# Graph attention on one core: an extra bf16 matmul behind each visit, and one-hots made four at a time

**Trace summary.** How to read it: one execution, slowest core, us unless ns; L and a number is a source line. 1 busy time by engine, 2 the same in 40 slices (tenths; PEclk the granted TensorE clock), 3 DMA queues, 4 the chain that set the end, 5 groups by cost and what they waited for, 6 DMA issues and landing times.

```text
span 6481.0 us, 165241 instructions
## 1 busy us (share of the span) xinstructions
PE 4197.5 (65%) x20857; PEld 3585.4 (55%) x20858; DVE 3577.5 (55%) x13807; ACT 1924.7 (30%) x6115; POOL 4578.4 (71%) x4824
## 2 busy tenths in 40 slices
PE   7788778888886535656655556653666655556655
PEld 7777777777775424444444444543444444444444
DVE  4455554555556735555555555573555555555557
ACT  2333443344433312222222222221222222222224
POOL 5677777777777277777777777727777777777772
PEclk6566675666655655555555555565555555555555
DMA  7444444444443122222223222212222223222232
GB/s 203 125 132 133 138 145 127 132 135 135 133 126 101 55 80 82 81 81 81 81 81 90 86 81 81 82 54 80 81 81 81 81 81 89 87 81 81 81 88 59
DMA packets 301567, 633.97 MB, mean 98 GB/s; under 512 B 124785, under 2 KB 175633, under 8 KB 300977
## 3 DMA queue, kind: packets, MB, share of 16 engines
q0 software_dynamic: 154064, 315.68, 18.5%
q1 hardware_dynamic: 85609, 201.68, 9.2%
q10 hardware_dynamic: 61304, 111.49, 5.4%
HBM read 604.92 MB, written 23.54 MB: 97 GB/s over the span
## 4 chain that ended last, share of the span: by engine, by line
POOL 44%; PE 27%; issue 19%; DVE 6%; ACT 1%; DMA 1%; DVEq 1%; ACTq 0%; POOLq 0%; SPq 0%
POOL ring L541 44%; PE bank L742 11%; PE bank L621 7%; PE bank L630 5%; PE bank L685 2%; ACT ring L982 1%; DVE hot L1326 1%; DVE nodes L1082 1%; DVE nodes L1321 0%; DVE stats L1090 0%; DMA tnat<-tcol 0%; DVEq L1321 0%; DVE hbuf L1135 0%; DVE ring L1292 0%; DVE bmax L1271 0%
## 5 line engine op out<-in xcount | busy, mean ns | idle before, releaser
L541 POOL DMA_INDIRECT ring<-table,ixs x4783 | 4545.4, 950 | 1756.1 <-issue 1666.6
L742 PE MATMUL bank<-ring,hot 128*128 (+1 forms) x9672 | 2632.9, 440 | 514.6 <-DVE hot L1326 254.4
L742 PEld LDWEIGHTS bank<-ring,hot 128*128 128x128 f32 x9672 | 2154.6, 313 | 745.8 <-issue 710.7
L1321 DVE TENSOR_TENSOR nodes<-nodes,bank 128x134 f32 x4836 | 1425.1, 295 | 1379.6 <-PE bank L742 965.8
L982 ACT ACTIVATE ring<-ring,wcol (+1 forms) x4836 | 1452.7, 388 | 149.7 <-DVE ring L1292 136.9
L1326 DVE TENSOR_SCALAR hot<-iota_row,rdcol 128x128 f32<-128x128 f32 x4836 | 1379.3, 305 | 68.8 <-issue 34.6
L970 ACT ACTIVATE wrow<-diff 62x128 f32<-62x128 f32 x81 | 25.0, 309 | 3335.3 <-DVE diff L1280 3279.3
L685 PE MATMUL bank<-dsplit,hot_t 128*128 x4836 | 683.1, 183 | 329.9 <-issue 84.8
L685 PEld LDWEIGHTS bank<-dsplit,hot_t 128*128 128x128 bf16 x4836 | 531.3, 118 | 604.8 <-issue 529.0
L697 PE MATMUL bank<-ident,scol 128*62 128x128 f32 (+1 forms) x81 | 31.8, 393 | 908.8 <-DVE scol L1239 908.8
L621 PEld LDWEIGHTS bank<-vcol,eat 128*128 128x128 f32 (+1 forms) x3136 | 593.0, 281 | 6.2 <-issue 5.7
(11 more groups left out here) (201 smaller groups left out, 1462.1 us busy)
## 6 DMA issues: line engine op xcount, KB each, us to landing
rdall<-rdrows SPq DMA_DIRECT2D x158, 992.0 KB
ring<-table SPq DMA_DIRECT2D x6400, 0.5 KB
ea<-in_edge_attr ACTq DMA_DIRECT2D x197, 512.0 KB
ring<-table,ixs POOLq DMA_INDIRECT x4783
traw<-tnat SPq DMA_DIRECT2D x1488, 1.5 KB
table<-hbuf SPq DMA_DIRECT2D x36, 256.0 KB, 2.3
strow<-struct SPq DMA_DIRECT2D x80, 77.5 KB
tirow<-tirows SPq DMA_DIRECT2D x54, 93.0 KB
```

Source lines behind the costliest of these rows:

```text
L541: p.indirect_dma_start(ring[:, h * G + k, 0:ROW], None, table, bass.IndirectOffsetOnAxis(ixs[:, h, k:k + 1], 0))\
L742: t.matmul(visit_sum(u), hot[:, u % 8, :], ring[:, bass.ds(h * G + q * HG + u, 1), :], start=True, stop=True)\
L1321: v.tensor_tensor(own, own, visit_sum(u), ALU.add)\
```

**Old kernel.**

- time, median of 3 (lowest to highest): 6492.57 us (6491.95 to 6498.44)
- profiled execution, its time and its span: 6482.78 us, 6481.0 us
- mean granted TensorE clock: 0.546 of full speed
- PE busy: 4197.5 us (65%)
- DVE busy: 3577.5 us (55%)
- ACT busy: 1924.7 us (30%)
- POOL busy: 4578.4 us (71%)
- chain that ended last: POOL 44%, PE 27%, issue 19%, DVE 6%
- gathers, L541: 4783, mean 950 ns
- one-hots, L1326: 4836, mean 305 ns

**Reference program.**

```python
def layer(h_in, p):
    Wl, asl, adl, Wel, ael, bl, gl, bel = p
    h = h_in @ Wl
    a = (h @ asl)[src_f] + (h @ adl)[dst_f] + ea_f @ (Wel @ ael)
    a = jnp.where(a > 0, a, 0.2 * a)
    m = jax.ops.segment_max(a, dst_f, num_segments=n)
    ea = jnp.exp(a - m[dst_f])
    denom = jax.ops.segment_sum(ea, dst_f, num_segments=n)
    alpha = ea / denom[dst_f]
    out = jax.ops.segment_sum(h[src_f] * alpha[:, None], dst_f, num_segments=n) + bl
    mu = jnp.mean(out, axis=-1, keepdims=True)
    var = jnp.var(out, axis=-1, keepdims=True)
    out = (out - mu) * jax.lax.rsqrt(var + 1e-05) * gl + bel
    return (out, None)
h, _ = jax.lax.scan(layer, x, (W, att_src, att_dst, W_e, att_edge, bias, ln_gamma, ln_beta))
```

**Change tried.** Two things. Behind each visit's matmul, in layer 0 and in the last two units of every layer, TensorE does one more matmul: the bf16 identity against the same identity repeated three times, 384 columns, into bank 0, which nobody reads. And VectorE makes the one-hots of a batch in one `tensor_tensor` of up to 128 x 512 elements instead of four `tensor_scalar`s of 128 x 128; TensorE waits for them once a batch.

```diff
                             for u in range(b0, b0 + n):
                                 gv = (g * 2 + q) * HG + u
-                                pe.wait_ge(s["hot_made"], gv + 1)
+                                if u == b0:
+                                    pe.wait_ge(s["hot_made"], (g * 2 + q) * NBT + bi + 1)
                                 pe.wait_ge(s["weighted"], gv + 1)
...
                                 t.matmul(visit_sum(u), hot[:, u % 8, :],
                                          ring[:, bass.ds(h * G + q * HG + u, 1), :], start=True, stop=True)\
                                     .then_inc(s["summed"], 1)
+                                if isinstance(l, int) or not picks:
+                                    t.matmul(banks[0][:, 0:3 * P], identb[:, :],
+                                             identb[:, :].unsqueeze(1).broadcast_to([P, 3, P]), start=True, stop=True)
...
-                        def one_hot(u):
-
-                            v.tensor_scalar(hot[:, u % 8, :], iota_row[:, :],
-                                            rdcol[:, bass.ds(first + q * HG + u, 1)], None, ALU.is_equal)\
-                                .then_inc(s["hot_made"], 1)
-                        for u in range(LEAD):
-                            one_hot(u)
+                        def one_hots(bi):
+
+                            b0, n = BATCH[bi]
+                            v.tensor_tensor(hot[:, b0 % 8:b0 % 8 + n, :], iota_row[:, :].unsqueeze(1).broadcast_to([P, n, P]),
+                                            rdcol[:, bass.ds(first + q * HG + b0, n)].unsqueeze(2).broadcast_to([P, n, P]),
+                                            ALU.is_equal).then_inc(s["hot_made"], 1)
+                        one_hots(0)
                         for bi, (b0, n) in enumerate(BATCH):
                             for u in range(b0, b0 + n):
-                                if u + LEAD < HG:
-                                    one_hot(u + LEAD)
                                 if u >= 2:
                                     accumulate(u - 2)
+                                if u == b0 + 1 and bi + 1 < NBT:
+                                    one_hots(bi + 1)
```

**Forecast.** Gathers were taken to bound layers 1 and 2, and a late TensorE to delay layer 0; about 45 us there and 15 to 20 us in the last units made about -60 us, so 6435 us, range 6395 to 6600.

**Effect.** Run time stayed within half a per cent, up by 0.44%.

The changed kernel takes 6503.43 us (median of 20 runs, 6491.0 to 6509.89), the kernel before 6478.26 us (median of 20): a ratio of 1.0044, 95% interval 1.0031 to 1.0056. It is slower, by some 25 us. The profiled execution after is the fastest of its 20 (6491.0 us, span 6489.3 us), that of before (6482.78 us) lies above its median, so the two profiles differ by only 8.2 us.

The account below looks back on a forecast made before the run.

Parts of the forecast that it names:

- nothing of the change could show in layers 1 and 2 except at their ends: Layers 1 and 2: gathers set the pace, 62 visits needing at least 77.5 us, so no gain or loss except at the ends.
- four one-hots in one instruction only free VectorE a little: VectorE: joined one-hots free it a little, which counts only in the last units; no separate size given.
- the price of a gather: GpSimd's gathers: each takes 950 ns, with 0.30 us before the next.
- The sum: Whole kernel: all gains together about -60 us, giving 6435 us.
- the case worked out for a slower kernel: Clock stays mostly low: batch 4.53 + 1.4 us, superblock 105 us, kernel about 6740 us; chance of slower 0.33.
- The clock: TensorE, layer 0: added dense work may bring 2.4 GHz soon after each chain and hold it; before, it stays low though busy.
- The price of the extra matmul: TensorE, each visit: about 0.35 us at the low clock, 0.17 at the high; a batch then takes 3.3 to 3.9 us.
- The gain in layer 0: Layer 0: superblocks fall under 77.5 us, and about 45 of GpSimd's 56 us of waits for freed slots come back.
- The last units: Last units, 186 visits: from TensorE's 0.55 to 0.6 us a visit to VectorE's about 0.48, some 15 to 20 us in all.

**Why the prediction was wrong.**

The forecast was 6435 us, a gain of 60 us; the kernel became slower by 25.

**The main cause: the one-hot made for four visits at once delays the gathers that set the pace.** VectorE now compares two SBUF inputs in an instruction of 670 ns. A gather that starts 0.05 us or more after it did can't end before 0.82 us after the one-hot's end, where it takes 0.94 us undisturbed. 454 gathers met it so and took 1.145 us on average, 91 us in all above 0.944 us each; in the kernel before, its shorter one-hots cost 15 us in this way. All 4783 gathers took 4624.1 us instead of 4545.4. With the extra matmul alone the kernel took 6418.69 us; with one input of the one-hots moved to PSUM and the rest of the change in place, 6406.07 us, against 6462.25 us of the kernel before on the same chip.

**The step that failed** is that nothing of the change could show in layers 1 and 2 except at their ends, and that four one-hots in one instruction only free VectorE a little. The gathers bound those layers, as said, but the price of a gather, taken as fixed at 950 ns, was not: VectorE sets part of it. In layers 1 and 2 it rose to 961 and 963 ns, and each layer took some 20 us longer. The sum held no term for it, and neither did the case worked out for a slower kernel, which looked only at the clock. The trace of before gave a hint: its gathers had a median of 944 ns and a mean of 950.

**The clock: right.** In the kernel before TensorE was busy in every window from 1245 to 1275 us, at 1.2 GHz, and the clock stayed there. In the changed kernel the granted clock went from 0.66 to 0.84 (400 to 1000 us) and from 0.59 to 0.81 (1000 to 1600 us). After a pause it fell to 0.50 for one window of 5 us and came back to 0.91 in the next, while the visits went on. The Trainium skill, on its page "TensorE: Matmul & The Clock Gate" (Part 1), says that activity releases the throttle; the busy but slow stretches of before show that being busy with this mostly float32 work did not reliably do it.

**The price of the extra matmul: right.** At 2.4 GHz a visit's matmul and the extra one come every 0.39 us, of which the extra one is 0.16 (0.17 was said). A batch of four visits with its edge work took some 3.1 to 3.5 us, where 3.3 to 3.9 were said.

**The gain in layer 0: about right.** The waits of GpSimd for free slots of the ring fell from 71.8 to 10.9 us over the trace with the extra matmul alone, and layer 0's gathers ended in 51 us less; 45 were said. But the trace of before, at 6482.8 us, is of a slower execution than those on the chip of the experiments (6462.25 us by their median), so that 51 us is rather too much: by the medians that kernel gained 43.6 us in all.

**The last units: mis-sized.** For the two closing units of 31 visits of each layer some 15 to 20 us were said, and hardly anything came. With the extra matmul alone the time from one layer's last gather to the next layer's first was 99.6 us after layer 0 and 111.0 after layer 1, against 107.8 and 107.5 before; from layer 2's last gather to the end it was 132.9 against 132.7. That is 4.5 us in all. At the start of that last stretch the granted clock was high (0.85, against 0.74 and then 0.50 before), but in the chain of waits TensorE's matmuls made room for VectorE's additions and one-hots (the visits' matmuls fell from 26 to 12% of the stretch, and the extra ones took 6), so VectorE and the waits between the two engines set the pace.

**The two parts do not add up.** The one-hots four at a time cost 0.39% by themselves and the extra matmul gains 0.72% by itself; together they lose 0.44%, as if the matmul brought nothing. In layer 0 both remove the same waits. Without the gathers' own time, GpSimd spent 561.5 us of layer 0's gathering before, 510.1 with the extra matmul alone, 518.0 with the one-hots alone and 511.2 with both. That gain is there only once, and the longer gathers come on top: 31 us in layer 0 with the one-hots alone, 39 with both.

**What to carry to other kernels.**

Where gathers issued by GpSimd set the pace, VectorE's instructions are part of their price even when VectorE has time to spare: look at the spread of the gather's duration, and at what VectorE was doing when a long one began. Joining small instructions into a long one with two SBUF inputs caught about as many gathers here (454 against 475) and held each for longer (0.20 us against 0.03); one input in PSUM took the delay away at the same length. And undo each part of a change on its own: here one part gained 44 us and the other gave back more.

**What the runs showed of the hardware.**

- A gather of 128 rows takes 944 ns by its median and follows the one before after 0.30 us. When a one-hot with two SBUF inputs had begun at least 0.05 us before it and still ran 0.13 us into it, the gather ended 0.82 us after the one-hot (0.81 to 0.83 in all 454 cases): where that ended 0.56 us after the gather's start, the gather took 1.38 us. In the changed kernel one-hots that began less than 0.04 us before the gather, or after its start, left it at 944 ns.
- VectorE's additions to the node tile, 128 x 134 in float32 with one input in PSUM, delayed no gather: 314 that met one in the same way took 0.944 us, 0.961 at most. The bf16 `tensor_scalar` of 128 x 512 that makes the one-hots for the picks did, with the same 0.82 us: of 125 gathers into which it still ran 0.15 us, 100 were longer than 0.965 us, 1.069 at most.
- The forms of the one-hot, by the mean gather over the trace: one input in PSUM, 512 wide, 947 ns; `tensor_scalar`, 128 wide, 951 ns; `tensor_tensor` with both in SBUF, 128 wide, 955 ns; the same, 512 wide, 967 ns. In layers 1 and 2 the first gives 946 ns and the second 950: the short `tensor_scalar` delays some gathers too, all that began 0.1 us or more after it and that it still ran 0.15 us into, and of those closer behind its start a part.
- Mostly float32 matmuls that kept TensorE busy 5.00 of 5.00 us, window after window from 1245 to 1275 us, were granted only 1.2 GHz. The same work had 2.4 GHz from 1215 to 1230 us, where TensorE was busy 4.2 to 4.7 of 5 us. With a bf16 matmul of 384 columns behind each visit the mean from 400 to 1600 us was 0.81 to 0.84 of full speed. Why that work counts for more wasn't tried.
